# Attention block: one order of work in quarters, with three PSUM tiles shared by maxima and scores

### What is the reference?

```python
# x: (16, 512, 32, 32) f32, NUM_HEADS = 8, NUM_GROUPS = 32
h = group_norm(x, norm_w, norm_b)
qkv = einsum('oc,bcl->bol', qkv_w, h.reshape(B, C, L)) + qkv_b[None, :, None]
qkv = transpose(qkv.reshape(B, 3, nh, hd, L), (1, 0, 2, 4, 3))   # hd = 64, L = 1024
q, k, v = (qkv[0], qkv[1], qkv[2])
attn = softmax(einsum('bnqd,bnkd->bnqk', q, k) * hd ** -0.5, axis=-1)
h = einsum('bnqk,bnkd->bnqd', attn, v)
h = transpose(h, (0, 1, 3, 2)).reshape(B, C, L)
h = einsum('oc,bcl->bol', proj_w, h) + proj_b[None, :, None]
return h.reshape(B, C, H, W) + x
```

### What was edited?

The step now runs in four periods of four units. TensorE does, in each: maximum, two score units, side product, maximum, score unit, maximum, four value units (of the period before), maximum, score unit, side product. Three PSUM tiles, `tiles[0]` to `tiles[2]`, each of two banks, take the place of `maxes` and `score`: maxima 0, 1 and 3 of a period go to tile 0, maximum 2 and the second score to tile 2, the other scores to tile 1. The totals of the keys and the group statistics move from `pv` and `side` to tile 2. Ten maxima are made ahead instead of nine. The order of the side products and of the work on the other engines follows; the reciprocal of the totals moves on VectorE from the end of block 1 to before the subtractions of period 1, and the low part of the normalised input moves on GpSimd to the start of the next step. The diff, cut to its core:

```diff
-    FIRST = ((0, K0), (0, K1), (0, Q0), (0, Q1), (0, V0), (0, V1), (1, K0))
-    MAXES_AHEAD = 9
+    FIRST = ((0, K0), (0, Q0), (0, K1), (0, Q1), (0, V0), (0, V1), (1, K0))
+    MAXES_AHEAD = 10
...
-            return [(t + 1, K1) if qkv else None, (t + 1, V0) if qkv else None,
-                    (t + 1, Q0) if qkv else None, (t + 1, V1) if qkv else None,
+            return [(t + 1, Q0) if qkv else None, (t + 1, V0) if qkv else None,
+                    (t + 1, K1) if qkv else None, (t + 1, V1) if qkv else None,
                     (t + 1, Q1) if qkv else None, (t - PAIRS, O0) if proj else None,
                     (t + 2, K0) if ahead else None, (t - PAIRS, O1) if proj else None]
...
 # TensorE
+                if m in (0, 1):
+                    pe.wait_ge(s_maxed, n)
+                elif m == 2:
+                    pe.wait_ge(s_sub, t.at(2 * LT, 4 * p + 4))
+                else:
+                    pe.wait_ge(s_maxed, n - 1)
...
+                max_tile(par if of == 0 else 1 - par, 1 if of == 0 else of - 1, i, tiles[2 if m == 2 else 0])
...
             def key_totals(t, par):
-                pe.wait_ge(s_oraw, t.at(2, 3))
                 pe.wait_ge(s_pool, t.at(14, 21))
...
-                    mm = pe.matmul(pv[ROW * row : ROW * row + ROW, :], ones[:], key_sums[par][qh][:, h, :], start=True, stop=True)
+                    mm = pe.matmul(tiles[2][ROW * row : ROW * row + ROW, 0, :], ones[:], key_sums[par][qh][:, h, :], start=True, stop=True)
...
+                for p in range(PERIODS):
+                    u = 4 * p
+                    maximum(t, par, p, 0, qkv)
+                    pe.wait_ge(s_sub, t.at(2 * LT, u + 2))
+                    scores(t, par, u, tiles[1])
...
+                    scores(t, par, u + 1, tiles[2])
+                    side_of(t, 2 * p)
+                    maximum(t, par, p, 1, qkv)
+                    pe.wait_ge(s_sub, t.at(2 * LT, u + 3))
+                    scores(t, par, u + 2, tiles[1])
+                    maximum(t, par, p, 2, qkv)
+                    for back in (4, 3, 2, 1):
+                        if p > 0:
+                            values(t, par, u - back)
+                        elif before:
+                            values(t - 1, 1 - par, 2 * LT - back)
+                    maximum(t, par, p, 3, qkv)
+                    pe.wait_ge(s_sub, t.at(2 * LT, u + 5))
+                    scores(t, par, u + 3, tiles[1])
+                    if p == 0 and before:
+                        last_of_tile_2(t, p, qkv)
+                        key_totals(t - 1, 1 - par)
...
+                    side_of(t, 2 * p + 1)
...
 # ScalarE
+                for p in range(PERIODS):
+                    if p == 2 and before:
+                        output_high(t - 1, 0)
+                        output_high(t - 1, 1)
+                    exponentials(t, 4 * p)
+                    side_evacuated(t, 2 * p)
+                    exponentials(t, 4 * p + 1)
+                    exponentials(t, 4 * p + 2)
+                    if p == 0 and before:
+                        output(t - 1, 1)
+                        total_rows(t - 1)
...
+                    exponentials(t, 4 * p + 3)
+                    side_evacuated(t, 2 * p + 1)
...
 # VectorE
+                for p in range(PERIODS):
+                    u = 4 * p
+                    maximum(t, p, 0, qkv)
+                    if p == 1 and before:
+                        inverses(t - 1)
+                    shifted(t, u, tiles[1])
+                    shifted(t, u + 1, tiles[2])
+                    maximum(t, p, 1, qkv)
+                    if side_groups(t)[2 * p]:
+                        side_low(*side_groups(t)[2 * p])
+                    shifted(t, u + 2, tiles[1])
+                    maximum(t, p, 2, qkv)
+                    maximum(t, p, 3, qkv)
+                    shifted(t, u + 3, tiles[1])
+                    if norm and p == 0:
                         statistics(t + AHEAD, [x_norm[:]])
...
 # GpSimd
+                    if p == 0 and normed_before(t):
+                        normed_low(t - 1 + AHEAD, x_norm[:])
```

More of the change, by code:

```diff
@@ L67, in build_attention_block @@
     assert D == 64 and HALF == 512 and CT == 4 and LT == 8 and PAIRS == CT and T % 2 == 0
-    BLOCKS = 8
+    PERIODS = 4
     ROW = 32
     K0, K1, Q0, Q1, V0, V1, O0, O1 = range(8)
-    FIRST = ((0, K0), (0, K1), (0, Q0), (0, Q1), (0, V0), (0, V1), (1, K0))
-    MAXES_AHEAD = 9
+    FIRST = ((0, K0), (0, Q0), (0, K1), (0, Q1), (0, V0), (0, V1), (1, K0))
+    RANK = {K0: 1, Q0: 2, K1: 3, Q1: 4}
+    MAXES_AHEAD = 10
     x_tiles = x.rearrange("b (t p) h w -> (b t) p (h w)", p=P)
@@ L164, in build_attention_block @@
         NORM_W, NORM_B, V_BIAS, V_SCALE = range(4)
-        score = [ctx.enter_context(nc.psum_tensor(f"score{i}", [P, 2, HALF], F32)) for i in range(2)]
-        maxes = ctx.enter_context(nc.psum_tensor("maxes", [P, 2, HALF], F32))
+        tiles = [ctx.enter_context(nc.psum_tensor(f"tile{i}", [P, 2, HALF], F32)) for i in range(3)]
         pv = ctx.enter_context(nc.psum_tensor("pv", [P, HALF], F32))
         side = ctx.enter_context(nc.psum_tensor("side", [P, HALF], F32))
-        max_banks = (maxes, score[0], score[1])
         turns = (side[:], pv[:])
@@ L255, in side_groups, with normed_before @@
             proj = k >= PAIRS
-            return [(t + 1, K1) if qkv else None, (t + 1, V0) if qkv else None,
-                    (t + 1, Q0) if qkv else None, (t + 1, V1) if qkv else None,
+            return [(t + 1, Q0) if qkv else None, (t + 1, V0) if qkv else None,
+                    (t + 1, K1) if qkv else None, (t + 1, V1) if qkv else None,
                     (t + 1, Q1) if qkv else None, (t - PAIRS, O0) if proj else None,
                     (t + 2, K0) if ahead else None, (t - PAIRS, O1) if proj else None]
+        def normed_before(t):
+            return t.loop is not None or 0 < t.k <= T - AHEAD
         def side_before_has_output(t):
@@ L385, in group_product @@
                 pe.wait_ge(s_stats, m.at(1, n))
-                pe.matmul(side[:, 0:n], group_mean[:], mean_var[:, 0:n, 0], start=True, stop=True).then_inc(s_gmean, n)
+                pe.matmul(tiles[2][:, 0, 0:n], group_mean[:], mean_var[:, 0:n, 0], start=True, stop=True).then_inc(s_gmean, n)
             def group_spread(m, n=1):
                 pe.wait_ge(s_spread, m.at(1, n))
-                pe.matmul(side[:, 8 : 8 + n], group_mean[:], spread[:, 0:n], start=True, stop=True).then_inc(s_gvar, n)
+                pe.matmul(tiles[2][:, 0, 8 : 8 + n], group_mean[:], spread[:, 0:n], start=True, stop=True).then_inc(s_gvar, n)
             group_product(Step(None, 0), AHEAD)
@@ L401, in _ @@
                 for c in range(CT):
-                    mm = pe.transpose(score[t % 2][:, 0, c * P : (c + 1) * P], w_row(t)[:, c * P : (c + 1) * P], ident[:])
+                    mm = pe.transpose(tiles[1 + t % 2][:, 0, c * P : (c + 1) * P], w_row(t)[:, c * P : (c + 1) * P], ident[:])
                 mm.then_inc(s_wt, 1)
@@ L434, in side_read @@
                 else:
-                    pe.wait_ge(s_qklo, target.at(4, group + 1))
+                    pe.wait_ge(s_qklo, target.at(4, RANK[group]))
             def side_product(target, group, bank=side[:]):
@@ L449, in side_product, with max_tile @@
                 mm.then_inc(s_side_full, 1)
-            def max_tile(n, par, qh, i, bank=maxes, banks=1):
+            def max_tile(par, qh, i, bank):
                 j, kh = divmod(i, 2)
-                if not (isinstance(n, int) and n < banks):
-                    pe.wait_ge(s_maxed, n + 1 - banks)
                 for h in range(2):
@@ L460, in max_tile, with maximum, last_of_tile_2, scores @@
                 mm.then_inc(s_max, 1)
[L462 to L475, removed]
+            def maximum(t, par, p, m, qkv):
+                n = t.at(2 * LT, MAXES_AHEAD + 4 * p + m)
+                step = MAXES_AHEAD - LT + 4 * p + m
+                if step >= 8 and not qkv:
+                    return
+                if m in (0, 1):
[4 more added lines that the diff above has]
+                    pe.wait_ge(s_maxed, n - 1)
+                if step == 8:
+                    pe.wait_ge(s_qkhi, (t + 1).at(4, RANK[Q0]))
+                if step == 9:
+                    pe.wait_ge(s_qkhi, (t + 1).at(4, RANK[K1]))
+                if step == 16:
+                    pe.wait_ge(s_qkhi, (t + 1).at(4, RANK[Q1]))
+                of, i = divmod(step, 8)
+                max_tile(par if of == 0 else 1 - par, 1 if of == 0 else of - 1, i, tiles[2 if m == 2 else 0])
+            def last_of_tile_2(t, p, qkv):
+                if MAXES_AHEAD - LT + 4 * p + 2 < 8 or qkv:
+                    pe.wait_ge(s_maxed, t.at(2 * LT, MAXES_AHEAD + 4 * p + 3))
+                else:
+                    pe.wait_ge(s_sub, t.at(2 * LT, 4 * p + 4))
+            def scores(t, par, u, bank):
                 qh, kt = divmod(u, LT)
@@ L484, in scores @@
                 for h, r in enumerate(half_rows):
```

(152 more changed lines are left out.)

1 line of the change is left out of this document (removed).

### What did one profiled run look like?

The page is one execution under the profiler, slowest core; times in us unless marked ns, Lnnn a source line. Parts: engine busy times, 40 slices in busy tenths (PEclk is TensorE's granted clock), DMA queues, the critical chain, the costliest instruction groups (busy, mean ns, idle before and its releaser), DMA issues.

```text
span 3661.3 us, 66195 instructions
## 1 busy us (share of the span) xinstructions
PE 3497.7 (96%) x23852; PEld 1449.2 (40%) x23852; DVE 2754.1 (75%) x2791; ACT 1972.2 (54%) x2413; POOL 2736.8 (75%) x1407
## 2 busy tenths in 40 slices
PE   1899999999999999999999999999999999999995
PEld 1333444444444344443444344344444444444332
DVE  7677777777777777777777777777777777777772
ACT  1355555555555555555555555555555555555452
POOL 1377878877877777877877777777787787787775
PEclk9999999999999999999999999999999999999998
DMA  2011121122222212212212122112112122221112
GB/s 93 18 48 36 53 71 53 56 68 60 61 58 59 57 62 59 63 55 60 65 53 63 61 54 70 54 53 71 54 53 71 55 54 68 59 56 50 48 53 75
DMA packets 215376, 213.04 MB, mean 58 GB/s; under 512 B 122080, under 2 KB 122336, under 8 KB 215008
## 3 DMA queue, kind: packets, MB, share of 16 engines
q1 hardware_dynamic: 215008, 208.37, 20.0%
HBM read 173.15 MB, written 34.61 MB: 57 GB/s over the span
## 4 chain that ended last, share of the span: by engine, by line
PE 83%; DVE 6%; DMA 4%; issue 4%; POOL 2%; ACT 1%; SPq 0%; DVEq 0%; POOLq 0%
PE pv L503 22%; PE side L411 9%; PE maxes L458 9%; PE side L413 8%; PE side L412 8%; PE score L489 5%; PE score L487 5%; PE score L485 5%; PE side L423 3%; PE side L424 3%; PE side L425 3%; DMA shift<-neg_rows 2%; DVE neg_max L840 2%; PE pv L513 2%; DVE prob_all L856 2%
## 5 line engine op out<-in xcount | busy, mean ns | idle before, releaser
L941 POOL TENSOR_TENSOR key_sums_all<-key_sums_all,prob_all 128x1024 f32<-128x1024 f32 x768 | 1811.9, 2359 | 385.1 <-ACT prob_all L623 343.2
L840 DVE TENSOR_REDUCE neg_max<-maxes 128x2 f32<-128x1024 f32 x1018 | 1244.4, 1222 | 632.2 <-PE maxes L458 627.3
L623 ACT ACTIVATE prob_all<-prob_all,exp_bias 128x1024 f32<-128x1024 f32 x1024 | 1162.2, 1146 | 985.0 <-DVE prob_all L856 977.9
L856 DVE TENSOR_TENSOR prob_all<-score,shift 128x1024 f32<-128x1024 f32 x1024 | 1202.5, 1216 | 143.1 <-DMA shift<-neg_rows 121.9
L503 PE MATMUL pv<-prob_all,v 128*64 128x512 f32 x4096 | 995.5, 607 | 0.0
L938 POOL TENSOR_TENSOR key_sums_all<-prob_all 128x1024 f32<-128x1024 f32 x128 | 301.6, 2356 | 423.1 <-ACT prob_all L623 423.1
L458 PE MATMUL maxes<-k_hi,q_hi 64*128 64x512 f16 x2036 | 415.1, 404 | 39.4 <-DVE neg_max L840 36.0
L503 PEld LDWEIGHTS pv<-prob_all,v 128*64 128x64 f32 x4096 | 249.2, 136 | 467.6 <-issue 465.1
L485 PE MATMUL score<-q_hi,k_hi 64*128 64x512 f16 x2048 | 391.6, 378 | 3.7 <-DVE prob_all L856 3.7
L489 PE MATMUL score<-q_hi,k_lo 64*128 64x512 f16 x2048 | 392.6, 379 | 0.0
L487 PE MATMUL score<-q_lo,k_hi 64*128 64x512 f16 x2048 | 391.8, 378 | 0.0
(11 more groups left out here) (112 smaller groups left out, 3281.3 us busy)
## 6 DMA issues: line engine op xcount, KB each, us to landing
shift<-neg_rows SPq DMA_DIRECT2D x256, 256.0 KB, 4.3
denom<-inverse_sums SPq DMA_DIRECT2D x256, 128.0 KB, 2.9
x_res<-in_x SPq DMA_DIRECT2D x128, 256.0 KB, 5.0
out_y<-y_tile SPq DMA_DIRECT2D x128, 256.0 KB, 2.2
x_norm<-in_x SPq DMA_DIRECT2D x58, 512.0 KB, 5.1
z_cols<-z_rows SPq DMA_DIRECT2D x256, 2.0 KB, 2.1
prob_all<-in_L_conv_qkv_w SPq DMA_DIRECT2D x3, 1024.0 KB, 13.0
o_hi<-in_x SPq DMA_DIRECT2D x4, 512.0 KB, 5.3
```

The lines of the kernel that those rows point to most:

```text
L623: act.activation(prob[u % SLOTS], prob[u % SLOTS], ACT.Exp, bias=exp_bias[:, 0:1], scale=SCALE).then_inc(s_exp, 1)
L840: dve.tensor_reduce(neg_max[qh][:, :, j, kh], bank[:], AX_X, ALU.max, negate=True).then_inc(s_maxed, 1)
L856: dve.tensor_tensor(prob[u % SLOTS], score[u % 2][:], shift[qh][:], ALU.add).then_inc(s_sub, 1)
L941: pool.tensor_tensor(acc, acc, prob[u % SLOTS], ALU.add).then_inc(s_pool, 1)
```

### What were the times without the change?

| what | value |
|---|---|
| median of three runs | 3661.13 us |
| profiled execution, its own time | 3663.15 us |
| its span in the trace | 3661.3 us |
| TensorE matmul, busy | 3497.7 us (96%) |
| VectorE, busy | 2754.1 us (75%) |
| GpSimd, busy | 2736.8 us (75%) |
| ScalarE, busy | 1972.2 us (54%) |
| mean granted TensorE clock | 0.992 |

### What was expected?

The prediction took TensorE to bound the kernel: 3661 us, less 69 us for fewer changes of form, plus 19 us for VectorE's hold, gives 3611 us, between 3588 and 3655 us, with chance 0.80 for faster.

### Faster or slower?

New time over old: 0.9824, so faster.

The changed kernel took 3597.24 us, the median of four runs (3589.19 to 3601.51), against 3661.16 us for the kernel before (3659.70 to 3661.28). The ratio is 0.9824 (95% interval 0.9806 to 0.9841), so it is faster by 1.8%, 64 us. The profiled execution took 3595.97 us with a span of 3594.1 us, 67.2 us less than the span before; TensorE's busy time fell from 3497.7 to 3432.2 us.

What follows compares the result with a forecast made beforehand.

Steps and rivals of the forecast that it cites:

- TensorE's stream bounds the step: Over one head pair of 54.1 us the chain is TensorE's own stream with hardly a gap; VectorE is busy 75%.
- the gain is changes of form: On TensorE, values entered and left once a quarter instead of twice: about 0.27 us a quarter saved, no product removed.
- The size of that gain: Fewer form changes on TensorE save 1.1 us a pair, 69 us over 64 pairs, giving 3592 us.
- The loss of 19 us by the hold of VectorE: Second quarter: reciprocal before two subtractions holds VectorE, third maxima tile comes late; 0.3 us a pair, 19 us.
- The strongest way to a slower kernel: Totals 1.5 us later than counted: TensorE stalls about 1.7 us a pair, 109 us against 69 saved, 3701 us.
- the shared tiles would be free in time: Three tiles passed between VectorE and TensorE in fixed order, each usually free about 1 us before TensorE asks.

### Why was the prediction right, and which of its terms were off?

The forecast was 3611 us (3588 to 3655); 3597.24 us was measured, inside the range and on the forecast side.

**That TensorE's stream bounds the step and the gain is changes of form: right, and the main cause.** The forecast said that no product is removed, and that the gain is fewer changes between score-shaped products and value products. TensorE pays about 0.12 us to come back from the values to score-shaped products and about 0.15 us to go into the values, and the change lets it do each once a quarter of a step instead of twice. Four value units in one stretch took 3.58 us, two stretches of two 3.74 us; a maxima tile behind a score took 0.22 us, behind another form 0.34 us. In a second series, on one chip, the values of the changed kernel were split in two stretches again and all else was kept: TensorE's undisturbed step grew from 52.83 to 53.86 us while its waits stayed (162.0 for 165.2 us). The kernel took 3668.80 us, against 3619.56 us for the changed kernel and 3673.93 us for the kernel before in that series. The Trainium skill states in its page TensorEngine Tiling (Array Packing), section Key Properties: "Changing tiling mode (not just tile) drains the TensorE". The traces agree as far as time goes, with 0.10 to 0.15 us for a change wherever it was read; the page gives no figure, and no row shows the draining itself.

**The size of that gain: somewhat low.** The forecast counted 1.1 us a step, 69 us. An undisturbed step gained 1.26 us: the forecast missed that the products of the group statistics, which have the form of the side products, now stand next to one (0.08 us twice a step). It also missed a gain from the new tiles and order: in the first three steps, without projections, the old kernel waited 12.1 us for its single maxima tile and ran at a granted clock of 0.97, the changed one waited 7.5 us at 1.00, and those steps became 12.1 us shorter together. With the values split in two again they stayed short.

**The loss of 19 us by the hold of VectorE: the step that did not happen as forecast.** The forecast held VectorE, by the reciprocal of the totals, "until about 3 us into the second" quarter, so that the third maxima tile of that quarter would come late and TensorE would wait 0.3 us a step. In a step from the middle of the run the reciprocal started at 1531.42 us, 1.98 us into that quarter (which began at 1529.44 us), with VectorE idle for 0.37 us. In 54 full steps TensorE waited in the second quarter 0.24 us in all. What the reciprocal costs runs through the transfers: the spread of the next maxima is issued behind the transfers of the reciprocals, about 2 us after the maxima are ready, and VectorE and TensorE wait in the third quarter. This was 10.3 us in the 54 steps of the profiled execution and 22.1 us in a second one of the changed kernel.

The forecast also did not have the five turns of the loop. They cost 15.6 us more than before in the profiled execution; in the second one they were 13.3 us above the shortest step where the kernel before had 5.9 us. At one, TensorE stood for 3.19 us, released by nothing that the profile shows, and then ran at a lower granted clock (0.81 and 0.85 in the two windows of 10 us from 810 us on). Why the turns became longer was not tested and stays open. Some 23 us of an ideal 76 us were lost, where 19 of 69 us had been forecast. That the two losses are alike in size is chance, since their causes differ.

**The strongest way to a slower kernel was the right neighbourhood, by another mechanism.** The forecast feared totals that come late and hold the subtractions, and with them the score tiles. With the reciprocal moved behind two subtractions, so that it held those no more, the kernel took 3723.50 us against 3619.56 us for the changed kernel beside it. The danger lies in the queue of transfers, in which the spread of the maxima stands behind that of the reciprocals: VectorE's waits for the spread maxima rose from 96.4 to 203.9 us.

**That the shared tiles would be free in time: mostly right.** In the 54 full steps TensorE waited 10.3 us for a subtraction that frees a tile and not at all for a reduction; the margin of about 1 us that the forecast counted was not measured. The fours needed the new tiles and order: fours with the old ones took 3940.38 us, against 3673.93 us for the kernel before on that chip, with 173.9 us of maxima waiting for their tile.

### What carries over to other kernels?

When TensorE's stream has no gaps, look at its steps: a first product after a change of tiling form that takes 0.1 us longer than the next ones is time to be saved by grouping products of one form. Grouping makes buffers live longer and their readers later, so count first which buffer each product needs back. When you place an instruction whose result is to be transferred, look at what stands behind that transfer in the queue, and not only at what the instruction delays on its own engine.

### What did the runs show of the hardware?

A wait of TensorE may cost more than its length. In the kernel with the reciprocal later (windows of 10 us: busy time and count of PE, PEld, DVE, ACT and POOL, granted clock, DMA share, GB/s; then the timeline), TensorE waited 2.48 us before 1715.05 us; afterwards the granted clock of the window was 0.83, part of it at the lower of the two levels (1.2 and 2.4 GHz), and four value units took 4.82 us instead of 3.65 us:

```profile
1705.00:1715.00 10.00, 7.57 (x78) 4.55 (x77) 4.09 (x5) 3.71 (x7) 6.12 (x4) 1.00 0.39 129
1715.00:1725.00 10.00, 9.69 (x45) 3.29 (x46) 7.63 (x7) 6.27 (x8) 8.47 (x6) 0.83 0.00 0
...
1715.05 0.39 PE L499 MATMUL tile<-q_hi,k_hi 64*128 64x512 f16 x2 [2.48 <-DVE prob_all L896]
1716.18 0.61 PE L458 MATMUL tile<-k_hi,q_hi 64*128 64x512 f16 x2 [0.26 <-DVE prob_all L896]
1716.73 4.82 PE L515 MATMUL pv<-prob_all,v 128*64 128x512 f32 x16
```

That kernel's mean granted clock was 0.985 against 0.993 for the changed kernel beside it. By an estimate from these two, 0.8% of 3728.7 us is 30 us, which is most of the 35 us by which its span grew more than its waits. Not every wait has this price: behind a wait of 1.90 us at a turn of the loop of the changed kernel (1249.14 us) the granted clock of the next 10 us was 1.00. At another turn it shows the lower clock too: the products below took 0.62 and 0.64 us, where the same lines took 0.41 and 0.38 us at 810 us (timeline):

```profile
816.97 0.62 PE L458 MATMUL tile<-k_hi,q_hi 64*128 64x512 f16 x2 [3.19 <-issue]
817.37 0.64 PE L499 MATMUL tile<-q_hi,k_hi 64*128 64x512 f16 x2
```

That step took 59.00 us, 6.2 us above the shortest, with a wait of 3.19 us.
